# Two graph layers in one kernel: residual adds and the fully masked rows move from GpSimd to VectorE and TensorE

## The edit

The node arrays are kept in the order in which the turned work comes out (`AT`), so the strided writes and the separate copies back to node order fall away. The layer 0 residual is made by VectorE in 16 pieces straight out of PSUM, which also sum each piece for the mean; the scale moves into ScalarE's copy. The layer 1 relu and addition are two VectorE passes out of PSUM, and the copy of the residual is a VectorE pass at the end of a step. The sums over fully masked rows become 32 products of TensorE into `acc0` with the flags as the moving operand, placed between the last two row products, and their mean is the bias of ScalarE's copy of `acc1`.

```diff
+AT = [8 * (t // 8) + 2 * (t % 4) + t // 4 % 2 for t in range(TILES)]
 # sync
-                sp.wait_ge(s_out, b + 1)
+                sp.wait_ge(s_drained, work_base(b + 1) + (W_OUT if l0 else 0) + 2)
                 sp.dma_start(out[b, :, :], left[:, AGG_T:AGG_T + ROW]).then_inc(s_stored, 16)
 # gpsimd
-            def add_layer0(b):
-                pool.wait_ge(s_deg, TILES * (b + 1))
-                nc.gpsimd.tensor_tensor(deg_out[:, :], deg_inv[:, :],
-                                        cst[:, C_SCALE:C_SCALE + 1].to_broadcast([P, TILES]), ALU.mult).then_inc(s_dw, 1)
...
-                nc.gpsimd.tensor_tensor(tch(x_norm[:, :]), tch(x_norm[:, :]), per_tile(deg_out),
-                                        ALU.mult).then_inc(s_aggs, 1)
-                nc.gpsimd.tensor_tensor(x1_next, x_norm[:, :], x_in[:, :], ALU.add).then_inc(s_x1, 1)
-            def lone(b):
...
-            def add_layer1(b, relu_at):
...
-            def move_x1(b):
...
                 if more:
-                    sum_unit(b + 2, SUMS_AHEAD_END[0])
-                lone(b)
-                if more:
-                    sum_unit(b + 2, SUMS_AHEAD_END[1])
+                    for n in SUMS_AHEAD_END:
+                        sum_unit(b + 2, n)
                     normalize(2 * (b + 2))
-                add_layer1(b, work_base(b + 1) + (W_STEP if l0 else 2))
 # vector
+            def add_layer0(b):
+                dve.wait_ge(s_deg, TILES * (b + 1))
+                for m in range(2):
+                    dve.wait_ge(s_filled, work_base(b) + W_AGG + m + 1)
+                    for t in range(8):
+                        n = 8 * m + t
+                        x1_made = nc.vector.scalar_tensor_tensor(
+                            x1_next[:, n * CH:(n + 1) * CH], bank(W_AGG + m)[:, t * CH:(t + 1) * CH], deg_inv[:, n:n + 1],
+                            x_in[:, n * CH:(n + 1) * CH], ALU.mult, ALU.add, ln_mean[:, n:n + 1])
+                    x1_made.then_inc(s_drained, 1)
+            def mean_x1(b):
+                dve.wait_ge(s_drained, work_base(b) + W_AGG + 2)
+                nc.vector.tensor_scalar(ln_mean[:, :], ln_mean[:, :], 1.0 / CH, None, ALU.mult).then_inc(s_mean, 1)
+            def add_layer1(b, base):
+                dve.wait_ge(s_x1m, b + 1)
+                for m in range(2):
+                    dve.wait_ge(s_filled, base + m + 1)
+                    nc.vector.scalar_tensor_tensor(left[:, AGG_T + m * HALF:AGG_T + (m + 1) * HALF], bank(base + m),
+                                                   0.0, x1[:, m * HALF:(m + 1) * HALF], ALU.max,
+                                                   ALU.add).then_inc(s_drained, 1)
+            def move_x1(b, after_out):
+                dve.wait_ge(s_drained, work_base(b) + (W_OUT + 2 if after_out else W_AGG + 2))
+                nc.vector.tensor_copy(x1[:, :], x1_next).then_inc(s_x1m, 1)
...
+                    if l0 and j == J_X1:
+                        add_layer0(b + 1)
                     if l0 and j == J_CENTER:
-                        dve.wait_ge(s_x1, b + 2)
-                        mean(2 * (b + 1) + 1, x1_next)
+                        mean_x1(b + 1)
...
                 if more:
                     variance(2 * (b + 2))
+                add_layer1(b, work_base(b + 1) + (W_OUT if l0 else 0))
+                if l0:
+                    move_x1(b + 1, True)
 # scalar
             def left_row(b, r, turns):
+                if r == 1:
+                    act.wait_ge(s_drained, base)
...
-                nc.scalar.activation(left[:, AGG_T:AGG_T + ROW], acc0[:, :], ACT.Copy).then_inc(s_agg, 1)
+                nc.scalar.activation(left[:, AGG_T:AGG_T + ROW], acc0[:, :], ACT.Copy,
+                                     scale=cst[:, C_SCALE:C_SCALE + 1]).then_inc(s_agg, 1)
-            def agg_back(b):
...
             def acc1_out(b):
-                act.wait_ge(s_acc1, b + 1)
-                nc.scalar.activation(left[:, LEAKY_T:LEAKY_T + ROW], acc1[:, :], ACT.Copy).then_inc(s_hpt, 1)
+                act.wait_ge(s_mm1, TILES * (b + 1))
+                act.wait_ge(s_lmean, b + 2)
+                nc.scalar.activation(left[:, LEAKY_T:LEAKY_T + ROW], acc1[:, :], ACT.Identity,
+                                     bias=lone_mean[:, 0:1]).then_inc(s_hpt, 1)
+            def lone_out(b):
+                act.wait_ge(s_lone, b + 2)
+                nc.scalar.activation(lone_mean[:, 0:1], acc0[:, 0:1], ACT.Copy, scale=1.0 / NODES).then_inc(s_lmean, 1)
-            def relu_out(base, k):
...
-                    act.wait_ge(s_lsm, b + 1)
+                lone_out(b)
+                if l0:
                     hidden_out(b + 1)
-                if more:
-                    act.wait_ge(s_var, 2 * (b + 2) + 1)
                 acc1_out(b)
-                relu_out(work_base(b + 1), W_OUT if l0 else 0)
 # tensor
-            def gather_lone(b):
-                pe.wait_ge(s_lsm, b + 1)
-                for q in range(CHUNKS):
-                    m = pe.matmul(chunk_of(acc1, q), lone_sum[:, :], uniform[:, 0:1].to_broadcast([P, CHUNK]),
-                                  start=False, stop=True)
-                m.then_inc(s_acc1, 1)
+            def gather_lone(b, l0):
+                pe.wait_ge(s_const, 1)
+                pe.wait_ge(s_flag, b + 1)
+                pe.wait_ge(s_agg, b + 2 if l0 else b + 1)
+                for half in range(2):
+                    for j in range(TILES):
+                        m = pe.matmul(acc0[half * CH:(half + 1) * CH, 0:2], hidden[:, j * CH:(j + 1) * CH],
+                                      flag[:, j:j + 2], start=(j == 0), stop=(j == TILES - 1))
+                m.then_inc(s_lone, 1)
...
                 gather_row(b, TILES - 2)
+                gather_lone(b, l0)
                 gather_row(b, TILES - 1)
-                gather_lone(b)
                 pe.wait_ge(s_hpt, b + 1)
                 turn_back(work_base(b + 1), W_OUT if l0 else 0, LEAKY_T)
```

More of the change, by code:

```diff
@@ L30 @@
 TINY = 1e-12
-LONE_STEPS = TILES.bit_length() - 1
+AT = [8 * (t // 8) + 2 * (t % 4) + t // 4 % 2 for t in range(TILES)]
+TILE_AT = [AT.index(n) for n in range(TILES)]
 UNIT = 8
@@ L129, in gnn_program @@
         dst = sb("dst", TILES)
-        flag = sb("flag", TILES)
+        flag = sb("flag", TILES + 1)
         part_sum = sb("part_sum", TILES * 4)
@@ L134, in gnn_program @@
         summed = sb("summed", CHUNKS)
-        lone_sum = sb("lone_sum", CH)
-        uniform = sb("uniform", 1)
-        one = sb("one", 1)
+        lone_mean = sb("lone_mean", 1)
         u_sb = src_row[0:RANK, :]
@@ L151, in gnn_program @@
         s_stored = sem("out_stored")
-        s_const = sem("small_consts_set")
+        s_half = sem("minus_half_set")
+        s_const = sem("flag_pad_set")
         s_filled = sem("work_filled")
@@ L184, in gnn_program @@
         s_flag = sem("lone_flags_made")
-        s_lone = sem("lone_hidden_made")
-        s_lsm = sem("lone_sum_made")
-        s_acc1 = sem("acc1_complete")
+        s_lone = sem("lone_hidden_summed")
+        s_lmean = sem("lone_mean_made")
         s_hpt = sem("acc1_copied")
-        s_out = sem("out_made")
         ident = cst[:, C_ID:C_ID + P]
@@ L258, in step @@
                     if j == J_CENTER and more:
-                        sp.wait_ge(s_x1, b + 2)
+                        sp.wait_ge(s_drained, work_base(b + 1) + W_AGG + 2)
                         load_x(b + 2)
@@ L281, in _ @@
                 load_adjt(0, j)
-            sp.wait_ge(s_x1, 1)
+            sp.wait_ge(s_drained, work_base(0) + W_AGG + 2)
             load_x(1)
@@ L321, in invert_degree @@
                 pool.wait_ge(s_degc, TILES * b + r + 1)
-                nc.gpsimd.tensor_tensor(deg_inv[:, r:r + 1], deg[:, r:r + 1], minus_half[:, r:r + 1],
+                nc.gpsimd.tensor_tensor(deg_inv[:, AT[r]:AT[r] + 1], deg[:, r:r + 1], minus_half[:, r:r + 1],
                                         ALU.pow).then_inc(s_deg, 1)
@@ L354, in normalize @@
                                         ALU.mult).then_inc(s_norm, 1)
-            def lone(b):
[L358 to L369, removed]
-            def add_layer1(b, relu_at):
-                pool.wait_ge(s_drained, relu_at)
-                res = left[:, AGG_T:AGG_T + ROW]
-                nc.gpsimd.tensor_tensor(res, res, x1[:, :], ALU.add).then_inc(s_out, 1)
-            def move_x1(b):
[L379 to L384, removed]
             def step(b, l0, more):
@@ L406, in step @@
                 if more:
-                    sum_unit(b + 2, SUMS_AHEAD_END[0])
-                lone(b)
-                if more:
-                    sum_unit(b + 2, SUMS_AHEAD_END[1])
+                    for n in SUMS_AHEAD_END:
+                        sum_unit(b + 2, n)
                     normalize(2 * (b + 2))
-                add_layer1(b, work_base(b + 1) + (W_STEP if l0 else 2))
-            nc.gpsimd.memset(minus_half[:, :], -0.5).then_inc(s_const, 1)
-            nc.gpsimd.memset(one[:, :], 1.0).then_inc(s_const, 1)
```

(79 more changed lines are left out.)

15 lines of the change are left out of this document (1 added, 14 removed).

## What the kernel has to compute

```python
def L0(x, W, U, w_scale):
    Ws = 0.5 * (W + swapaxes(W, -1, -2))
    K = Ws * sigmoid(U @ U.T)[None]
    d = rsqrt(maximum(K.sum(-1), 1e-12))
    K = K * d[:, :, None] * d[:, None, :]
    return w_scale * einsum('bnm,bmc->bnc', K, x)

def L1(inp, adj, W, a):
    h = einsum('bnf,fo->bno', inp, W)
    lh = leaky_relu(h, 0.2)
    e = (lh @ a[:64, 0])[:, :, None] + (lh @ a[64:, 0])[:, None, :]
    dj = 0.8 * adj + 0.2 * e
    att = softmax(where(dj > 0, dj, -1e12), axis=1)
    return relu(einsum('bij,bjo->bio', att, h))

h = maximum(layernorm(x), 0); x = x + L0(h, adj, U, w_scale)
h = maximum(layernorm(x), 0); x = x + L1(h, adj, W, a)
```

## The kernel as it stood

| | |
|---|---|
| time, median of 3 runs | 1288.72 us |
| span of the profiled execution | 1287.3 us |
| VectorE (DVE) busy | 1106.8 us, 86% |
| TensorE (PE) busy | 874.8 us, 68% |
| GpSimd (POOL) busy | 825.8 us, 64% |
| ScalarE (ACT) busy | 672.4 us, 52% |
| DMA | 286.31 MB, mean 222 GB/s |

### Its profile

How to read it: one execution, slowest core, us unless ns; L and a number is a source line. 1 busy time by engine, 2 the same in 40 slices (tenths; PEclk the granted TensorE clock), 3 DMA queues, 4 the chain that set the end, 5 groups by cost and what they waited for, 6 DMA issues and landing times. The chain is left out here.

```text
span 1287.3 us, 16602 instructions
## 1 busy us (share of the span) xinstructions
PE 874.8 (68%) x3888; PEld 371.5 (29%) x3888; DVE 1106.8 (86%) x2386; ACT 672.4 (52%) x1546; POOL 825.8 (64%) x454
## 2 busy tenths in 40 slices
PE   7792579465885578655795658856687468957554
PEld 3341234132331224212341323313243123413111
DVE  4624898998989899898989989898998999897994
ACT  5351357552674447553485536654376444855553
POOL 5959865678657766667656786577675877632002
PEclk9896799687995889877997879959898779969667
DMA  6857467755586556665567555866557746443550
GB/s 221 287 169 304 154 227 278 287 211 222 172 340 222 212 204 244 262 249 205 208 262 284 202 229 199 314 224 245 205 207 268 280 171 246 163 163 131 202 189 34
DMA packets 48647, 286.31 MB, mean 222 GB/s; under 512 B 5408, under 2 KB 7584, under 8 KB 21920
## 3 DMA queue, kind: packets, MB, share of 16 engines
q1 hardware_dynamic: 48560, 285.50, 60.1%
HBM read 281.28 MB, written 4.19 MB: 222 GB/s over the span
## 5 line engine op out<-in xcount | busy, mean ns | idle before, releaser
L707 ACT ACTIVATE exps<-adjt,low 128x512 f32<-128x512 f32 x512 | 337.8, 688 | 174.9 <-DVE adjt L505 174.7
L313 POOL TENSOR_TENSOR k_rows<-pair 128x1024 f32<-128x1024 f32 (+1 forms) x192 | 370.9, 1941 | 27.7 <-PE work L828 19.9
L924 PE MATMUL acc<-adjt,weighed 128*64 128x512 f32 x1024 | 302.2, 724 | 119.4 <-ACT weighed L718 119.2
L505 DVE SCALAR_TENSOR_TENSOR adjt<-adjt,dst,exps 128x512 f32<-128x512 f32 x512 | 361.6, 743 | 19.8 <-ACT exps L707 15.5
L495 DVE CUSTOM_DVE_ANT_0 adjt<-adjt,src_row 128x2048 f32<-128x2048 f32 x128 | 335.8, 2623 | 38.1 <-issue 23.0
L322 POOL TENSOR_TENSOR deg_inv<-deg,minus_half 128x1 f32<-128x1 f32 x128 | 189.7, 1483 | 169.1 <-DVE deg L470 169.0
L456 DVE CUSTOM_DVE_ANT_0 k_rows<-k_rows,gate 128x1024 f32<-128x1024 f32 (+1 forms) x192 | 260.5, 1380 | 29.6 <-POOL k_rows L313 24.8
L849 PE MATMUL acc<-k_rows,scaled 128*64 128x512 f32 (+3 forms) x640 | 184.2, 585 | 50.8 <-ACT scaled L633 50.8
L849 PE MATMUL acc<-left,scaled 128*64 128x512 f32 (+3 forms) x576 | 159.0, 540 | 39.6 <-ACT scaled L633 39.5
L623 ACT ACTIVATE left<-work 128x512 f32<-128x512 f32 (+3 forms) x288 | 147.6, 517 | 45.5 <-PE work L828 34.7
L828 PE MATMUL work<-cst,k_rows 128*128 128x128 f32 x960 | 147.4, 288 | 24.8 <-ACT left L623 11.1
(11 more groups left out here) (63 smaller groups left out, 815.9 us busy)
## 6 DMA issues: line engine op xcount, KB each, us to landing
adjt<-adj_t SPq DMA_DIRECT2D x128, 1024.0 KB, 5.1
pair<-adj_pairs SPq DMA_DIRECT2D x80, 1024.0 KB, 5.2
pair<-adj_pairs SPq DMA_DIRECT2D x16, 896.0 KB, 5.0
pair<-adj_pairs SPq DMA_DIRECT2D x16, 768.0 KB, 6.1
pair<-adj_pairs SPq DMA_DIRECT2D x16, 640.0 KB, 4.0
pair<-adj_pairs SPq DMA_DIRECT2D x16, 512.0 KB, 3.7
pair<-adj_pairs SPq DMA_DIRECT2D x16, 384.0 KB, 3.3
x_in<-x_rows SPq DMA_DIRECT2D x8, 512.0 KB, 6.5
```

The source lines that it names most:

```text
L313: nc.gpsimd.tensor_tensor(k_rows[:, at:at + w], p[:, 0:w], p[:, w:2 * w], ALU.add).then_inc(s_sum, 1)
L505: nc.vector.scalar_tensor_tensor(a, a, dst[:, j:j + 1], exps[:, (q % 2) * CHUNK:(q % 2 + 1) * CHUNK], ALU.is_lt, ALU.mult, part_sum[:, 4 * ...
L707: nc.scalar.activation(exps[:, (q % 2) * CHUNK:(q % 2 + 1) * CHUNK], adjt[j % ADJT_SLOTS][:, q * CHUNK:(q + 1) * CHUNK], ACT.Exp, bias=low ...
L924: m = pe.matmul(chunk_of(acc1, q), weighed[j % 2][:, :], adjt[j % ADJT_SLOTS][:, q * CHUNK:(q + 1) * CHUNK], start=(j == 0), stop=False)
```

## A guess before measuring

It took VectorE, busy 86% of the span, as the bound; +15 (busy time) +18 (turns) -11 (layer 0 residual) -8 (tail) -3 (first batch) = +11 us, predicting 1,299 us, range 1,270 to 1,318.

## Measured

New time over old: 1.019, so slower.

The kernel takes 1314.42 us (median of 4 runs, 1308.07 to 1320.85) against 1289.69 us for the kernel before on the same chip: ratio 1.019, 95% interval 1.0152 to 1.0228. The change makes it 24.7 us slower. Its profiled execution took 1310.49 us with a span of 1308.7 us; the spans of the two profiles are 21.4 us apart.

What follows compares the result with a forecast made beforehand.

Steps and rivals of the forecast that it cites:

- the turn of the batch decides: Between batches: VectorE must wait for the turned output, add it and copy the residual before the next step.
- the restart would come later by about 5 us: At each batch turn: VectorE begins the next step 5 us later than before.
- GpSimd's relief: At each batch turn: freed GpSimd returns 2 to 3 us, leaving 2 to 3 us lost.
- the output come no earlier: Batch end: masked-row products cost 4 to 7.5 us, replacing 2.63 us and a 2.43 us wait; no earlier output.
- tail: End of the kernel: shorter without 2.34 us of addition and some 6 us of lone sums; -8 us.
- +15 for busy time: VectorE over the whole kernel: 50 us of new work against about 25 us relief and the dropped reduction; +15 us.
- -11 for the residual of layer 0: VectorE's wait of 11.0 us in all for the layer 0 residual goes; -11 us.
- -3 for the first batch: First batch: saves about 3 us.
- seven equal turns: All seven batch turns: each loses 2 to 3 us, 18 us together.
- The new work: VectorE: PSUM pieces, two 512-column passes and a 1024-column copy per batch add 50 us in all.
- the relief: VectorE's two big SBUF passes: less stretching beside GpSimd gives back about 25 us.
- The small passes out of PSUM: VectorE per batch: 16 pieces of 64 columns at 0.2 to 0.25 us each, near 4 us.

## Review

### Why it became slower, though the engine that bounds it has less to do

**Main cause.** The change gave VectorE, the bounding engine, the last act of a batch: to read the layer 1 output out of PSUM. VectorE's instructions start in the order of the program in every timeline here, and so it did not begin the next batch's first tile before TensorE's last products, ScalarE's copy and TensorE's turning back were through. Before, ScalarE and GpSimd brought in the output while VectorE was already taking the loop's edge. VectorE stood idle for this output 49.8 us in all, and the gap behind the loop's back edge, which now came right after that wait and the copy, grew from 4.5 to 6.3 us in the mean of five turns. With nothing changed but the place of these instructions, behind the first passes of the next step, the time fell from 1296.28 to 1262.1 us (the loop cut alike in both); with the output alone given back to ScalarE and GpSimd it fell from 1314.42 to 1284.71 us. Both undo the loss of 24.7 us. How the loss divides between the wait, the longer gap and TensorE's clock is known only roughly: with VectorE's loop written out the changed kernel took 1283.27 us, and the kernel before, its loop cut where no gap was left, 1271.63 us, so that without gaps on either side 11.6 us remain.

**Where the forecast was right.** It said that the turn of the batch decides, that VectorE would have to wait there for the turned output, and that the restart would come later by about 5 us, of which GpSimd's relief returns 2 to 3. The five looped turns give 2.5 us each: the turn itself (tile 0 to tile 1) grew by 4.9 us and the tile before it by 0.6 in the mean, and tiles 1 to 3 gave back 3.0. That the 5 us came out is in part luck. The forecast had the output come no earlier; it came 3.1 us earlier, since the products for the masked rows took 3.6 us in place of a wait of 2.43 and 2.63 us of products. In the first turn VectorE was through with its own work 3.7 us sooner after the turn's start. On the other side the gap behind the back edge, which the forecast left as it was, grew by 1.8 us in the mean.

**The sum against the profiles.** The spans are 21.4 us apart where the forecast had 11. Its three terms outside turn and tail (+15 for busy time, -11 for the residual of layer 0, -3 for the first batch) come to +1, and those stretches measured about +0.5: three errors that cancelled. The turns, with the tiles around them, cost 25.7 us in place of 18, and the end was 4.9 us shorter in place of 8. These two are what the forecast of 1,299 us lacked in the profile.

**The step that failed: seven equal turns.** The forecast took the loss of a looped turn seven times (18 us). The last turn is another: there is no batch after next to begin, VectorE runs out of work 12.17 us before the output, and the turn went from 8.1 to 20.9 us. Less the 2.3 us that tiles 1 to 3 give back, it costs 10.6 us where the forecast had 2.6, and that is all that the turns lacked. Most of it can be seen before the change is made, by asking of each unrolled step at the end which work stands between VectorE's last pass and the output: in the kernel before, VectorE was through with this batch at 1179.6 us and ScalarE began the output at 1188.28, some 8.6 us later:

```profile
1178.89 0.74 DVE L505 SCALAR_TENSOR_TENSOR adjt<-adjt,dst,exps 128x512 f32<-128x512 f32 x1
...
1181.10 2.65 DVE L495 CUSTOM_DVE_ANT_0 adjt<-adjt,src_row 128x2048 f32<-128x2048 f32 x1 [1.45 <-DMA adjt<-adj_t]
...
1188.28 1.08 ACT L735 ACTIVATE left<-work 128x512 f32<-128x512 f32 x2 [0.75 <-PE work L873]
```

The rest is TensorE's clock, whose mean grant was 0.64 from the small products on: with the loop cut elsewhere the same turn ran at full clock, the wait was 9.01 us and the turn 17.6. This is the turn of the changed kernel:

```profile
1195.52 1.94 PE L894 MATMUL acc<-adjt,weighed 128*64 128x512 f32 x8
1197.29 4.28 PE L906 MATMUL acc<-flag,hidden 128*64 128x2 f32 x61
...
1201.75 3.65 PE L894 MATMUL acc<-adjt,weighed 128*64 128x512 f32 x7
...
1205.44 1.11 ACT L698 ACTIVATE left<-acc,lone_mean 128x1024 f32<-128x1024 f32 x1 [2.37 <-PE acc L894]
1206.61 1.97 PE L843 MATMUL work<-cst,left 128*128 128x128 f32 x8 [1.21 <-ACT left L698]
1207.84 1.47 DVE L502 SCALAR_TENSOR_TENSOR left<-work,x 128x512 f32<-128x512 f32 x2 [12.17 <-PE work L843]
```

**Busy time: wrong sign, and no use.** The forecast had VectorE's busy time rise by 15 us; it fell by 20.3. The new work was sized well (50 us forecast, 53 measured), and the relief was about twice the 25 us of the forecast, some 54 us: the gate products lost 29.8 us, the logits 11.3 us, and the small passes on means and variances most of the rest. That is not 20 us of time, though. A part fell at the end of a step, where VectorE then waited; the 19.5 us by which tiles 1 to 3 became shorter are in the sum of the turns; and from tile 4 to tile 11 nothing moved by more than 0.02 us. On how passes over SBUF are stretched beside GpSimd, this case agrees with the Trainium skill, page SBUF — State Buffer, section SBUF: two separate sides, which says that a VectorE instruction with two SBUF inputs and a GpSimd instruction that reads SBUF exclude each other for a whole instruction: the gate product of 1024 columns takes 1.23 us alone and 2.9 to 3.0 us beside GpSimd, and the masking pass with one operand in PSUM took 743 ns in every kernel.

**The 11 us for the residual of layer 0** were counted in full; they were one wait in the first batch and fell to 5.6 us, and the whole stretch up to the first logits of batch 1 became only 1.2 us shorter. The section of the small passes costs 0.5 us per batch more than before, so moving that residual to VectorE is nearly even.

**Rivals.** The small passes out of PSUM: refuted, they are all in the kernel of 1262.1 us. The products for the masked rows: they stand in the chain that VectorE waits for (30 us of TensorE in all), and with 60 of the 64 instructions per batch left out the time fell to 1291.71 us; but the output comes earlier with them than with GpSimd's halving before, and all of them are in the kernels of 1262.1 and 1284.71 us, where VectorE does not wait for the output at the end of a step (save the last in the first of them). The back edge of the loop: cutting the loop elsewhere gave 17.8 us to the kernel before and 18.1 us to the changed one, so that cut leaves the loss as it was. It has a share all the same, for the gap grew by 1.8 us in each of five turns (9 us), and 10.5 us of gaps were left in the changed kernel after the cut and none in the kernel before. TensorE's clock: not tested by a run of its own; what it cost in single turns is in the last section.

### What to carry to other kernels

Work that drains the end of a long chain should not be given to the bounding engine at the point where the chain ends: give it to an engine with slack, or put it behind the next stage's first passes (here worth 34 us). When relief of a shared engine is counted, ask in which stretch it falls; lower busy time in front of a wait is no time. And treat the last, shorter iterations as stretches of their own.

### What the runs showed that was not expected

**The back edge.** VectorE stood for 4.43 to 4.67 us behind each of five back edges in the kernel before, 6.23 to 6.44 us in the changed one, 9.05 to 9.24 us when the wait ahead of it was shortened, and 5.4 to 5.7 us with the output given back to ScalarE and GpSimd, while with the edge moved into the midst of busy tiles it was 2.1 us in the mean, or under 0.4 us in the kernel before. Writing out the changed kernel's VectorE loop gave 31.2 us. The instruction packets in the traces fit a fetch: the last one before the restart lies in the half microsecond that begins at 292.5 us (restart 294.94), at 296.5 us (298.50) and at 297.5 us (299.69). A longer gap also holds more of these packets: in the first turn 1 in the gap of 4.46 us, 2 in that of 5.70, 4 in that of 6.38 and 5 in that of 9.24; in the third turn 1, 1, 4 and 4. Which engine's packets these are isn't shown, nor why the gap grows when the edge is reached earlier. The Trainium skill, page Runtime: NRT & Kernel Launch, section Instruction fetch mechanics, says that a taken branch whose target is outside the small window of loaded instructions must wait for a transfer before it goes on. The gaps agree with it; the page gives no duration for it.

**The clock after the small products.** TensorE's products of 2 columns were followed, in two of the first six turns of the changed kernel and in the seventh, by a fall of the granted clock. The windows of two turns (us, busy us of each engine, granted clock in the column before the last two):

```profile
281.00:290.00 9.00, 7.72 (x86) 5.38 (x86) 4.64 (x10) 3.77 (x7) 4.17 (x2) 1.00 0.86 333
...
590.00:600.00 10.00, 8.72 (x83) 5.25 (x82) 4.53 (x10) 3.66 (x7) 4.81 (x2) 0.83 0.76 275
```

In the first the clock is 2.4 GHz throughout, and the seven 512-column instructions behind the small ones take 1.91 us; in the second the mean is 0.83, part of the window at 1.2 GHz, and the same seven take 3.32 us:

```profile
591.61 3.46 PE L906 MATMUL acc<-flag,hidden 128*64 128x2 f32 x61
...
595.11 3.32 PE L894 MATMUL acc<-adjt,weighed 128*64 128x512 f32 x7
```

VectorE's wait there is 5.84 us in place of 4.43. The fall goes with no single kernel: with the changed kernel's loop cut elsewhere it came in five of the first six turns, with VectorE's loop written out in five of them too, with the output pass put off in three, and with the output given back to ScalarE and GpSimd, all small products in place, in none of the six. With the sum cut short to 4 instructions all six waits were 1.03 us. So the small products are part of it and not the whole; what else decides is open. The lower clock is a likely reason why the changed kernel's times spread over 13 us and those with the short sum over 5: of its four runs the two at 1308 and 1310 us had a mean granted clock of 0.839 and 0.834, those at 1318 and 1321 us 0.830 and 0.827. That this is the cause of the spread is argued, not shown.
